# The sums of x1's second statistics ahead of A's low half on VectorE, in a two-layer graph network kernel

## The chip, the cores and the metric

The kernel runs on one core of a Trainium2 chip. The metric is the device time of one launch in microseconds. Five instruction streams work side by side and meet at semaphores: TensorE (PE in the profile, PEld its weight loads), VectorE (DVE), ScalarE (ACT), GpSimd (POOL) and SyncE (SP), which issues the DMAs.

## The reference, cut to what matters

There are 32 independent graphs; for each, x and adj are 256 x 256 in float32.

```
h   = relu(layernorm(x))
agg = (adj @ h) / max(rowsum(adj), 1e-6)
x1  = x + relu([h, agg] @ W.T)                  # first layer

h2  = relu(layernorm(x1))                       # "second statistics": mean and variance of x1's rows
H   = (adj != 0)                                # second layer, a hypergraph convolution applied twice
A   = H B^-1 H.T                                # B = column counts of H
Dn  = 1 / (H @ adj[0])                          # zero where the sum is zero
g   = relu(Dn * (A @ h2) @ W1.T + b1)
q   = layernorm(g) * gamma + beta, times W2.T
out = x1 + Dn * (A @ q) + b2 + h2
```

## The kernel before, in words

Everything is in float32 accuracy on a matmul unit fed with rounded operands: each operand X of a product is stored as a high half X_hi (rounded, written by ScalarE) and a low half X_lo = X - X_hi (a subtraction on VectorE or GpSimd), and a product is three matmuls: hi times hi, hi times lo, lo times hi. A 256-row operand lies in two chunks of 128 partitions, c = 0 and 1.

The graphs are software-pipelined. One call of `step(b)` on each engine works on several graphs at once: `done` is graph b-1, `b` itself, `first` is b+1, `ahead` is b+2, `far` is b+3, `next_` is b+4. The order of the work on each engine is written out by hand, as a list of calls in `step`. Engines wait only on semaphores; an engine's own stream is in order. A fill part runs the first round (round 0, graph g0 as `b` and g1 as `first`), a hardware loop runs four steps per turn, one more copy follows for the leftover steps, and a drain part ends the last graphs z0, z1, z2. A round takes about 14.5 us.

A round on TensorE is: `uT(b)` (12 matmuls of 256 columns: A times h2, transposed), `R(first)` (12), `A(first, 0)` (4), `hidden(b)` (12 of 512 columns, W1), `A(first, 1)` (4), `y_out(done)` (12), 8 transposes of g, `QV(ahead)` (12 of 512 columns, Wab) and `q_raw(b, 0)`, `q_raw(b, 1)` (24 of 256 columns, W2). Then the next round's `uT` follows. `uT` waits for the low half of h2 and both chunks of A's low half:

```
pe.wait_ge(h2_lo_ready, g.count(1))
pe.wait_ge(A_lo_ready, g.count(NC))
```

The chain that brings h2, for graph `first`, goes over four engines. VectorE makes x1 (`residual`), its statistics (`stats_2`: two `bn_stats`, one for each chunk) and their sums (`aggr_2`: two `bn_aggr`, which write mean and variance to mv2 and signal mv2_ready). GpSimd's `norm2` (four small operations: ve, nm, rstd, nmr) makes scale and bias from mv2. ScalarE's `h_2` writes h2, then it runs `V_high` and `Q_copy` of chunk 0 of `ahead`, then `h2_high` (tile h_hi). GpSimd's `h2_low` (tile h_lo) writes the low half and signals h2_lo_ready. The profile leaves out numbers in names, so h2 is printed as h, mv2 as mv, x1 as x.

The other thing VectorE does in that place is A's: TensorE leaves A for chunk c in PSUM (ps_A[c], 256 columns, and in column 256 the sum for D). ScalarE copies it to A_hi. VectorE's `A_low` before the change takes the column of D (a 128x1 maximum with a tiny constant) and subtracts for A_lo. `H_T(ahead)` makes the 0/1 matrix of the next graph and its counts, `count_1` clamps the counts, `gT_low` writes the low half of the transposed g, for which `q_raw` waits. `D_rec` and `D_n` make Dn from D.

Of the kernel before, what the change touches and what calls it, by code (L numbers as in the profile page):

```python
# [48 lines left out]
def gnn_two_layers_kernel(nc, x, xT, adjT, WabT, W1T, b1, gamma, beta, W2T, b2, out):  # L49
# [16 lines left out]
    NC, HC = N // P, HID // P  # L66
# [8 lines left out]
    with ExitStack() as ctx:  # L75
# [56 lines left out]
        g = sb("g", [P, NC, HID])  # L132
# [90 lines left out]
        g0, g1, g2, g3, g4 = (Graph(0, k, B) for k in range(5))  # L223
        z0, z1, z2 = (Graph(0, B - 3 + k, B) for k in range(3))
# [470 lines left out]
        def _(dve):  # L695
# [22 lines left out]
                dve.scalar_tensor_tensor(out=g[:, c, :], in0=ps_w1(g_)[c][:, :], scalar=Dn[g_.slot4][:, c:c + 1],  # L718
                                         in1=b1_bc[:, :], op0=ALU.mult, op1=ALU.add).then_inc(conv1_ready, 1)

            def A_low(g, c):
                dve.wait_ge(A_hi_ready, g.count(NC, c + 1))
                dve.tensor_scalar(D[:, c:c + 1], ps_A[c][:, N:N + 1], TINY, None, ALU.max)
                dve.tensor_tensor(A_lo[g.slot4][:, c, :], ps_A[c][:, 0:N],
                                  A_hi[g.slot4][:, c, :].bitcast(F32), ALU.subtract).then_inc(A_lo_ready, 1)

# [86 lines left out]
            def aggr_2(g):  # L813
                for c in range(NC):
                    i = dve.bn_aggr(mv2[:, c, :], stats2[:, c, :])
                i.then_inc(mv2_ready, 1)

            def H_T(g):
                dve.wait_ge(adj_loaded[g.slot], g.dma_count())
                if g.plus(-1).exists:  # L820
                    dve.wait_ge(A_ready, g.plus(-1).count(NC))
                for c in range(NC):
                    i = dve.tensor_scalar(HT[:, c, :], adjT_s[g.slot][:, c, :], 0.0, None, ALU.not_equal,
                                          ALU.add, accum_out=cnt[:, c:c + 1])
                i.then_inc(HT_ready, 1)

            def count_1(g):
                dve.wait_ge(HT_ready, g.count(1))
                dve.tensor_scalar(cnt1[:, :], cnt[:, :], 1.0, None, ALU.max).then_inc(cnt1_ready, 1)
# [18 lines left out]
            def gT_low(g, c):  # L848
                low_half(gT_hi_ready, g.count(NC, c + 1), gT_lo[:, c, :, :], ps_gT[c], gT_hi[:, c, :, :], gT_lo_ready)
# [16 lines left out]
            def step(b):  # L866
                done, first, ahead, next_ = b.plus(-1), b.plus(1), b.plus(2), b.plus(4)
                if ahead.exists:
                    centre_xT(ahead)
                if b.exists:  # L870
                    uT_low(b)
                if first.exists:
                    degrees(first)
                if done.exists:
                    dve.wait_ge(rstd3_ready, done.count(1))
                    final_q(done, 0)
                if first.exists:
                    deg_rec(first)
                if done.exists:
                    final_q(done, 1)  # L880
                if first.exists:
                    aggregate(first)
                if b.exists:
                    dve.wait_ge(Dn_ready, b.count(1))
                    conv1(b, 0)
                if ahead.exists:
                    hT_low(ahead)
                if b.exists:
                    conv1(b, 1)
                if first.exists:  # L890
                    residual(first)
                    stats_2(first)
                    dve.wait_ge(stats2_ready, first.count(1))
                    A_low(first, 0)
                    aggr_2(first)
                if ahead.exists:
                    H_T(ahead)
                if ahead.exists:
                    count_1(ahead)
                if b.exists:  # L900
                    gT_low(b, 0)
                if first.exists:
                    A_low(first, 1)
                if done.exists:
                    final_y(done)
                if b.exists:
                    gT_low(b, 1)
                if ahead.exists:
                    B_e(ahead)
                if next_.exists:  # L910
                    stats_1(next_)
                if first.exists:
                    D_rec(first)
                if next_.exists:
                    aggr_1(next_)
                if ahead.exists:
                    V_low(ahead, 0)
                if first.exists:
                    D_n(first)
                if ahead.exists:  # L920
                    Be_low(ahead)
                    V_low(ahead, 1)

            def fill():
                stats_1(g0)
                aggr_1(g0)
                centre_xT(g0)
                hT_low(g0)
                wab_low(0)
                wab_low(1)  # L930
                stats_1(g1)
                aggr_1(g1)
                H_T(g0)
                count_1(g0)
                B_e(g0)
                Be_high(g0)
                Be_low(g0)
                V_low(g0, 0)
                V_low(g0, 1)
                centre_xT(g1)  # L940
                stats_1(g2)
                hT_low(g1)
                aggr_1(g2)
                degrees(g0)
                deg_rec(g0)
                aggregate(g0)
                residual(g0)
                stats_2(g0)
                dve.wait_ge(stats2_ready, 1)
                aggr_2(g0)  # L950
                A_low(g0, 0)
                A_low(g0, 1)
                stats_1(g3)
                aggr_1(g3)
                H_T(g1)
                count_1(g1)
                D_rec(g0)
                B_e(g1)
                h2_low(g0)
                D_n(g0)  # L960
                Be_high(g1)
                V_low(g1, 0)
                Be_low(g1)
                V_low(g1, 1)
                B_low(g1)
                uT_low(g0)
                centre_xT(g2)
                degrees(g1)
                deg_rec(g1)
                aggregate(g1)  # L970
                dve.wait_ge(rows_loaded, 16 * (1 + NC))
                dve.wait_ge(Dn_ready, 1)
                conv1(g0, 0)
                hT_low(g2)
                conv1(g0, 1)
                residual(g1)
                stats_2(g1)
                H_T(g2)
                dve.wait_ge(stats2_ready, 2)
                aggr_2(g1)  # L980
                A_low(g1, 0)
                count_1(g2)
                gT_low(g0, 0)
                A_low(g1, 1)
                gT_low(g0, 1)
                B_e(g2)
                stats_1(g4)
                h2_low(g1)
                aggr_1(g4)
                D_rec(g1)  # L990
                V_low(g2, 0)
                D_n(g1)
                Be_low(g2)
                V_low(g2, 1)
# [23 lines left out]
            def drain():  # L1018
                uT_low(z1)
                degrees(z2)  # L1020
                dve.wait_ge(rstd3_ready, z0.count(1))
                final_q(z0, 0)
                deg_rec(z2)
                final_q(z0, 1)
                aggregate(z2)
                dve.wait_ge(Dn_ready, z1.count(1))
                conv1(z1, 0)
                residual(z2)
                stats_2(z2)
                dve.wait_ge(stats2_ready, z2.count(1))  # L1030
                aggr_2(z2)
                conv1(z1, 1)
                A_low(z2, 0)
                A_low(z2, 1)
                D_rec(z2)
                gT_low(z1, 0)
                D_n(z2)
                h2_low(z2)
                gT_low(z1, 1)
                final_y(z0)  # L1040
                uT_low(z2)
                dve.wait_ge(rstd3_ready, z1.count(1))
                final_q(z1, 0)
                final_q(z1, 1)
                dve.wait_ge(Dn_ready, z2.count(1))
                conv1(z2, 0)
                conv1(z2, 1)
                stats_3(0)
                dve.wait_ge(stats3_ready, 1)
                gT_low(z2, 0)  # L1050
                aggr_3(0)
                stats_3(1)
                dve.wait_ge(stats3_ready, 2)
                gT_low(z2, 1)
                aggr_3(1)
                final_y(z1)
                final_q_last(0)
                q_low(0)
                final_q_last(1)
                q_low(1)  # L1060
                final_y_last(0)
                final_y_last(1)
# [242 lines left out]
```

## Time and profile before

| | |
|---|---|
| median of 3 runs | 492.81 us (492.75 to 492.89) |
| the profiled execution's own time | 492.43 us |
| its span in the trace | 490.3 us |
| TensorE busy | 479.9 us, 98% |
| VectorE busy | 424.6 us, 87% |
| ScalarE busy | 382.4 us, 78% |
| GpSimd busy | 322.1 us, 66% |

The span runs from the first to the last instruction that the trace shows; the device time is 2.1 us more. A busy share is an average over the span. In the rows below, a number in square brackets at the end of a row is idle time of that engine just before the instruction, and what ended it. Matmuls overlap, so what counts on TensorE is the distance from one start to the next, not the duration of one.

### The profile page before, as it was taken

How to read it: one execution, taken by the hardware profiler on the slowest of the kernel's cores; microseconds unless marked ns; L12 is line 12 of the kernel's file. 1: busy time of each engine (PE TensorE's matmuls, PEld its weight loads, DVE VectorE, ACT ScalarE, POOL GpSimd, SP SyncE). 2: the span in 40 equal slices, each digit the busy share in tenths (PEclk: the TensorE clock that was granted, in tenths of full speed). 3: DMA queues.
4: the chain of work that ended last, by engine and by line, in shares of the span. 5: the costliest groups of instructions: out<-in, count | busy, mean ns of one | idle time of the engine just before them, and what ended most of it. 6: DMA issues, size and time to landing. Idle time of an engine off the chain costs nothing.

```text
span 490.3 us, 10961 instructions
## 1 busy us (share of the span) xinstructions
PE 479.9 (98%) x3256; PEld 442.8 (90%) x3256; DVE 424.6 (87%) x1327; ACT 382.4 (78%) x992; POOL 322.1 (66%) x505
## 2 busy tenths in 40 slices
PE   7899999999999999999999999999999999999986
PEld 7788989999999999999999999999999999999975
DVE  5888888998888898888898888899888889888875
ACT  3867887877888877888877788787788787788762
POOL 3686766667766667766666876666776666776533
PEclk9999999999999999999999999999999999999999
DMA  8534543344543344553334554334454334540001
GB/s 274 156 34 76 97 93 83 48 92 75 96 93 91 63 63 75 96 95 91 71 54 79 92 96 92 76 50 91 76 96 93 91 58 70 78 75 23 23 23 43
DMA packets 48725, 39.75 MB, mean 81 GB/s; under 512 B 10816, under 2 KB 48064, under 8 KB 48704
## 3 DMA queue, kind: packets, MB, share of 16 engines
q1 hardware_dynamic: 48704, 39.50, 42.4%
q8 instruction: 10, 0.16, 0.1%
q14 instruction: 11, 0.09, 0.1%
HBM read 27.27 MB, written 8.39 MB: 73 GB/s over the span
## 4 chain that ended last, share of the span: by engine, by line
PE 90%; DVE 4%; ACT 2%; issue 1%; DMA 1%; POOL 1%; SPq 0%; DVEq 0%; POOLq 0%; ACTq 0%
PE bank L1071 79%; PE bank L1168 5%; PE bank L1134 3%; PE bank L1128 3%; DMA WabT_raw<-WabT 1%; DVE g L718 1%; DVE x L803 0%; ACT g L541 0%; DVE stats L810 0%; ACT h L557 0%; DVE hT_lo L738 0%; DVE Wab_lo L698 0%; POOL rstd L361 0%; DVE gT_lo L703 0%; POOL h_lo L372 0%
## 5 line engine op out<-in xcount | busy, mean ns | idle before, releaser
L372 POOL TENSOR_TENSOR h_lo<-h,h_hi 128x512 fp32r<-128x512 f32 x29 | 37.6, 1296 | 71.0 <-ACT h_hi L563 71.0
L1071 PE MATMUL bank<-W_hi,gT_hi 128*128 128x256 f32 x256 | 72.4, 283 | 1.0 <-DVE gT_lo L703 1.0
L1071 PE MATMUL bank<-W_lo,gT_hi 128*128 128x256 f32 x256 | 72.4, 283 | 0.0
L1071 PE MATMUL bank<-W_hi,gT_lo 128*128 128x256 f32 x256 | 72.4, 283 | 0.0
L541 ACT ACTIVATE g<-g 128x512 f32<-128x512 f32 x64 | 40.5, 632 | 22.5 <-DVE g L718 22.0
L525 ACT ACTIVATE gT_hi<-bank 128x512 fp32r<-128x512 f32 x64 | 38.4, 601 | 24.0 <-PE bank L1168 24.0
L1071 PE MATMUL bank<-Wab_hi,hT_hi 128*128 128x512 f32 x128 | 53.3, 416 | 0.5 <-DVE Wab_lo L698 0.5
L703 DVE TENSOR_TENSOR uT_lo<-bank,uT_hi 128x512 fp32r<-128x512 f32 x32 | 22.1, 692 | 36.0 <-ACT uT_hi L529 36.0
L718 DVE SCALAR_TENSOR_TENSOR g<-bank,Dn,b_bc 128x512 f32<-128x512 f32 x64 | 48.0, 750 | 6.0 <-PE bank L1071 3.7
L1071 PEld LDWEIGHTS bank<-W_hi,gT_hi 128*128 128x128 f32 x256 | 49.0, 191 | 2.8 <-issue 1.4
L557 ACT ACTIVATE h<-x,nmr,rstd 128x256 f32<-128x256 f32 x64 | 35.0, 594 | 21.1 <-POOL nmr L363 21.1
L1071 PE MATMUL bank<-Wab_lo,hT_hi 128*128 128x512 f32 x128 | 50.5, 395 | 0.0
L1071 PE MATMUL bank<-W_hi,uT_hi 128*128 128x512 f32 x128 | 50.4, 394 | 0.0
L1071 PE MATMUL bank<-Wab_hi,hT_lo 128*128 128x512 f32 x128 | 50.4, 394 | 0.0
L1071 PE MATMUL bank<-W_hi,uT_lo 128*128 128x512 f32 x128 | 50.3, 393 | 0.0
L1071 PEld LDWEIGHTS bank<-W_lo,gT_hi 128*128 128x128 f32 x256 | 49.0, 191 | 1.3
L1071 PE MATMUL bank<-W_lo,uT_hi 128*128 128x512 f32 x128 | 49.8, 389 | 0.0
L1071 PEld LDWEIGHTS bank<-W_hi,gT_lo 128*128 128x128 f32 x256 | 49.0, 191 | 0.0
L533 ACT ACTIVATE q_hi<-q 128x256 fp32r<-128x256 f32 x64 | 26.8, 418 | 25.0 <-DVE q L713 20.6
L353 POOL TENSOR_TENSOR q_lo<-q,q_hi 128x256 fp32r<-128x256 f32 x62 | 44.8, 744 | 1.6 <-ACT q_hi L533 1.6
L568 ACT ACTIVATE squares<-g,nmean 128x512 f32<-128x512 f32 x62 | 44.3, 724 | 0.0
L703 DVE TENSOR_TENSOR gT_lo<-bank,gT_hi 128x512 fp32r<-128x512 f32 x64 | 43.6, 681 | 0.8 <-ACT gT_hi L525 0.7
(132 smaller groups left out, 1756.0 us busy)
## 6 DMA issues: line engine op xcount, KB each, us to landing
x_s<-x SPq DMA_DIRECT2D x32, 256.0 KB, 2.9
xT_s<-xT SPq DMA_DIRECT2D x32, 256.0 KB, 3.1
adjT_s<-adjT SPq DMA_DIRECT2D x32, 256.0 KB, 2.7
out<-y SPq DMA_DIRECT2D x31, 256.0 KB, 2.2
mean_bc<-mean_row SPq DMA_DIRECT2D x29, 128.0 KB, 6.3
WabT_raw<-WabT SPq DMA_DIRECT2D x2, 256.0 KB, 5.2
W2T_raw<-W2T SPq DMA_DIRECT2D x1, 512.0 KB, 5.7
W1T_raw<-W1T SPq DMA_DIRECT2D x1, 512.0 KB, 6.9
```

Source lines behind the costliest of these rows:

```text
L353: pool.tensor_tensor(q_lo[:, c, :], q[:, c, :], q_hi[:, c, :].bitcast(F32), ALU.subtract).then_inc(q_lo_ready, 1)
L372: pool.tensor_tensor(h2_lo[:, :, :], h2[:, :, :], h2_hi[:, :, :].bitcast(F32), ALU.subtract).then_inc(h2_lo_ready, 1)
L525: act.activation(gT_hi[:, c, :, :], ps_gT[c], ACT.Copy).then_inc(gT_hi_ready, 1)
L533: act.activation(q_hi[:, c, :], q[:, c, :], ACT.Copy).then_inc(q_hi_ready, 1)
L541: act.activation(g[:, c, :], g[:, c, :], ACT.Relu, accum_out=gsum[:, c:c + 1]).then_inc(g_ready, 1)
L557: i = act.activation(h2[:, c, :], x1[:, c, :], ACT.Relu, scale=rstd2[:, c:c + 1], bias=nmr2[:, c:c + 1])
L568: i = act.activation(squares[:, c, :], g[:, c, :], ACT.Square, scale=HID ** -0.5, bias=nmean3[:, c:c + 1], accum_out=var3[:, c:c + 1])
L703: dve.tensor_tensor(out_, whole, hi.bitcast(F32), ALU.subtract).then_inc(lo_ready, 1)
L718: dve.scalar_tensor_tensor(out=g[:, c, :], in0=ps_w1(g_)[c][:, :], scalar=Dn[g_.slot4][:, c:c + 1], in1=b1_bc[:, :], op0=ALU.mult, op1=ALU ...
L1071: i = pe.matmul(out_[:, 0:rhs.shape[-1]], lhsT, rhs, start=n == 0, stop=n == len(pairs) - 1)
L1128: pe.matmul(ps_A[c][:, 0:N + 2], HT[:, e, part(c)], B_hi[:, e, :], start=e == 0, stop=False)
L1168: i = pe.transpose(ps_gT[c][:, o, :], g[:, c, part(o)], ident[:, :])
```

## The change

`A_low` is split in two: `D_column` holds the wait on A_hi_ready and the D column, `A_low` only the subtraction. In `step`, and in the fill part for g1, the two operations of `aggr_2(first)` now stand between the D column of chunk 0 and A's low half of chunk 0. For g1 the fill part had `H_T(g2)` ahead of `aggr_2(g1)`; there it now stands behind `A_low(g1, 0)`, as in `step`. For g0 in the fill part and z2 in the drain part the same two operations are issued in the same order as before.

```
-            def A_low(g, c):
+            def D_column(g, c):
                 dve.wait_ge(A_hi_ready, g.count(NC, c + 1))
                 dve.tensor_scalar(D[:, c:c + 1], ps_A[c][:, N:N + 1], TINY, None, ALU.max)
+
+            def A_low(g, c):
                 dve.tensor_tensor(A_lo[g.slot4][:, c, :], ps_A[c][:, 0:N],
                                   A_hi[g.slot4][:, c, :].bitcast(F32), ALU.subtract).then_inc(A_lo_ready, 1)
...
                     dve.wait_ge(stats2_ready, first.count(1))
+                    D_column(first, 0)
+                    aggr_2(first)
                     A_low(first, 0)
-                    aggr_2(first)
                 if ahead.exists:
                     H_T(ahead)
...
                 if first.exists:
+                    D_column(first, 1)
                     A_low(first, 1)
...
                 stats_2(g1)
-                H_T(g2)
                 dve.wait_ge(stats2_ready, 2)
+                D_column(g1, 0)
                 aggr_2(g1)
                 A_low(g1, 0)
+                H_T(g2)
                 count_1(g2)
                 gT_low(g0, 0)
+                D_column(g1, 1)
                 A_low(g1, 1)
```

On VectorE, in a step of the loop, from the statistics of x1 to A's low half of chunk 1, before (L810 are the statistics, L815 the sums, L723 the column of D, L823 is `H_T`):

```order
L810 BN_STATS stats<-x 128x6 x2
L723 TENSOR_SCALAR D<-bank 128x1
L724 TENSOR_TENSOR A_lo<-bank,A_hi 128x256
L815 BN_AGGR mv<-stats 128x2 x2
L823 TENSOR_SCALAR HT,cnt<-adjT_s 128x256 x2
L829 TENSOR_SCALAR cnt<-cnt 128x2
L703 TENSOR_TENSOR gT_lo<-bank,gT_hi 128x512
L723 TENSOR_SCALAR D<-bank 128x1
L724 TENSOR_TENSOR A_lo<-bank,A_hi 128x256
```

The same place in the changed kernel, where the lines from A's low half on have moved down by two:

```order
L812 BN_STATS stats<-x 128x6 x2
L723 TENSOR_SCALAR D<-bank 128x1
L817 BN_AGGR mv<-stats 128x2 x2
L726 TENSOR_TENSOR A_lo<-bank,A_hi 128x256
L825 TENSOR_SCALAR HT,cnt<-adjT_s 128x256 x2
L831 TENSOR_SCALAR cnt<-cnt 128x2
L703 TENSOR_TENSOR gT_lo<-bank,gT_hi 128x512
L723 TENSOR_SCALAR D<-bank 128x1
L726 TENSOR_TENSOR A_lo<-bank,A_hi 128x256
```

The two sums and the low half of chunk 0 have changed places; everything behind them stands where it stood. In the fill part, for g1 as `first` and g2 as `ahead`, VectorE's order before was:

```order
L810 BN_STATS stats<-x 128x6 x2
L823 TENSOR_SCALAR HT,cnt<-adjT_s 128x256 x2
L815 BN_AGGR mv<-stats 128x2 x2
L723 TENSOR_SCALAR D<-bank 128x1
L724 TENSOR_TENSOR A_lo<-bank,A_hi 128x256
L829 TENSOR_SCALAR cnt<-cnt 128x2
```

There it is now as in the loop:

```order
L812 BN_STATS stats<-x 128x6 x2
L723 TENSOR_SCALAR D<-bank 128x1
L817 BN_AGGR mv<-stats 128x2 x2
L726 TENSOR_TENSOR A_lo<-bank,A_hi 128x256
L825 TENSOR_SCALAR HT,cnt<-adjT_s 128x256 x2
L831 TENSOR_SCALAR cnt<-cnt 128x2
```

The 0/1 matrix of g2 has moved behind A's low half, directly in front of the count that reads its result. The order on the other four engines is the same.

## Rows read from the trace of the kernel before

**Rows 1.** The page: busy time by engine, and the chain that ended last.

```profile
PE 479.9 (98%) x3256; PEld 442.8 (90%) x3256; DVE 424.6 (87%) x1327; ACT 382.4 (78%) x992; POOL 322.1 (66%) x505
...
PE 90%; DVE 4%; ACT 2%; issue 1%; DMA 1%; POOL 1%; SPq 0%; DVEq 0%; POOLq 0%; ACTq 0%
```

**Rows 2.** Waits of all engines: us in total, times, longest.

```profile
POOL h_lo L372 <- ACT h_hi L563: 71.0, 29, 2.4
...
POOL ve L358 <- DVE mv L815: 27.8, 31, 1.9
...
ACT h L557 <- POOL nmr L363: 21.1, 31, 1.8
```

**Rows 3.** Timeline of TensorE at uT's start, three rounds: start, us, instruction.

```profile
242.02 0.37 PE L1071 MATMUL bank<-A_hi,h_hi 128*128 128x256 f32 x1
242.23 0.28 PE L1071 MATMUL bank<-A_lo,h_hi 128*128 128x256 f32 x1
...
256.63 0.28 PE L1071 MATMUL bank<-A_hi,h_hi 128*128 128x256 f32 x1
256.75 0.28 PE L1071 MATMUL bank<-A_lo,h_hi 128*128 128x256 f32 x1
...
271.16 0.35 PE L1071 MATMUL bank<-A_hi,h_hi 128*128 128x256 f32 x1
```

**Rows 4.** Timeline of the weight loads in front of uT, same first two rounds.

```profile
242.00 0.19 PEld L1071 LDWEIGHTS bank<-A_hi,h_hi 128*128 128x128 f32 x1
...
256.52 0.19 PEld L1071 LDWEIGHTS bank<-A_hi,h_hi 128*128 128x128 f32 x1
```

**Rows 5.** Timeline of GpSimd: norm2's first operation, h2's low half, two rounds.

```profile
236.81 0.20 POOL L358 TENSOR_TENSOR ve<-mv,eps_ln 128x2 f32<-128x2 f32 x1 [0.86 <-DVE mv L815]
...
240.65 1.29 POOL L372 TENSOR_TENSOR h_lo<-h,h_hi 128x512 fp32r<-128x512 f32 x1 [2.45 <-ACT h_hi L563]
...
255.18 1.30 POOL L372 TENSOR_TENSOR h_lo<-h,h_hi 128x512 fp32r<-128x512 f32 x1 [2.45 <-ACT h_hi L563]
```

**Rows 6.** Weight loads around the first losing round, and TensorE at the last.

```profile
66.69 0.19 PEld L1071 LDWEIGHTS bank<-W_hi,gT_lo 128*128 128x128 f32 x1
67.13 0.19 PEld L1071 LDWEIGHTS bank<-A_hi,h_hi 128*128 128x128 f32 x1 [0.25 <-POOL h_lo L372]
...
358.69 0.37 PE L1071 MATMUL bank<-A_hi,h_hi 128*128 128x256 f32 x1
```

**Rows 7.** Timeline of VectorE at the place of the change, and its second A_lo.

```profile
236.09 0.16 DVE L723 TENSOR_SCALAR D<-bank 128x1 f32<-128x1 f32 x1
236.17 0.41 DVE L724 TENSOR_TENSOR A_lo<-bank,A_hi 128x256 fp32r<-128x256 f32 x1
236.50 0.24 DVE L815 BATCH_NORM_AGGREGATE mv<-stats 128x2 f32<-128x6 f32 x2
236.65 0.39 DVE L823 TENSOR_SCALAR_CACHE_REDUCE HT<-adjT_s 128x256 fp32r<-128x256 f32 x1
...
238.16 0.41 DVE L724 TENSOR_TENSOR A_lo<-bank,A_hi 128x256 fp32r<-128x256 f32 x1
```

**Rows 8.** Timeline of ScalarE in that round: h2 and its high half.

```profile
238.24 1.09 ACT L557 ACTIVATE h<-x,nmr,rstd 128x256 f32<-128x256 f32 x2 [0.67 <-POOL nmr L363]
...
239.95 0.62 ACT L563 ACTIVATE h_hi<-h 128x512 fp32r<-128x512 f32 x1
```

**Rows 9.** Timeline of GpSimd in the fill part, g1's norm2.

```profile
31.46 1.29 POOL L406 TENSOR_TENSOR y<-y,h 128x512 f32<-128x512 f32 x1
32.70 0.20 POOL L358 TENSOR_TENSOR ve<-mv,eps_ln 128x2 f32<-128x2 f32 x1
```

**Rows 10.** The weight load of q_raw in that round.

```profile
238.93 0.19 PEld L1071 LDWEIGHTS bank<-W_hi,gT_hi 128*128 128x128 f32 x1
```

**Rows 11.** Timeline of VectorE: Dn, and the next round's uT_lo.

```profile
241.31 0.66 DVE L733 SCALAR_TENSOR_TENSOR Dn<-D,Drec 128x2 f32<-128x2 f32 x1
...
244.36 0.69 DVE L703 TENSOR_TENSOR uT_lo<-bank,uT_hi 128x512 fp32r<-128x512 f32 x1 [1.09 <-ACT uT_hi L529]
```

**Rows 12.** Dn over the whole span: duration ns min/median/max.

```profile
L733 DVE SCALAR_TENSOR_TENSOR Dn<-D,Drec x32: 149/658/667, 22.7 to 470.9; 128x2 f32<-128x2 f32 x32
```

More of the change, by code:

```diff
@@ L719, in conv1, with D_column, A_low @@
                                          in1=b1_bc[:, :], op0=ALU.mult, op1=ALU.add).then_inc(conv1_ready, 1)
-            def A_low(g, c):
+            def D_column(g, c):
                 dve.wait_ge(A_hi_ready, g.count(NC, c + 1))
                 dve.tensor_scalar(D[:, c:c + 1], ps_A[c][:, N:N + 1], TINY, None, ALU.max)
+            def A_low(g, c):
                 dve.tensor_tensor(A_lo[g.slot4][:, c, :], ps_A[c][:, 0:N],
@@ L893, in step @@
                     dve.wait_ge(stats2_ready, first.count(1))
+                    D_column(first, 0)
+                    aggr_2(first)
                     A_low(first, 0)
-                    aggr_2(first)
                 if ahead.exists:
@@ L902, in step @@
                 if first.exists:
+                    D_column(first, 1)
                     A_low(first, 1)
@@ L950, in fill @@
                 aggr_2(g0)
-                A_low(g0, 0)
-                A_low(g0, 1)
+                for c in range(NC):
+                    D_column(g0, c)
+                    A_low(g0, c)
                 stats_1(g3)
@@ L977, in fill @@
                 stats_2(g1)
-                H_T(g2)
                 dve.wait_ge(stats2_ready, 2)
+                D_column(g1, 0)
                 aggr_2(g1)
                 A_low(g1, 0)
+                H_T(g2)
                 count_1(g2)
                 gT_low(g0, 0)
+                D_column(g1, 1)
                 A_low(g1, 1)
@@ L1032, in drain @@
                 conv1(z1, 1)
-                A_low(z2, 0)
-                A_low(z2, 1)
+                for c in range(NC):
+                    D_column(z2, c)
+                    A_low(z2, c)
                 D_rec(z2)
```

## The prediction, made before the run

> **What bounds the kernel now.** I read the page first: TensorE is busy 98% of the span and the chain that ended last is 90% TensorE [rows 1]. So only what makes TensorE start something later than it could can be won, and the page's busy share says that there is little of it. The waits come next. The ones on the path of the change look large: GpSimd waits 27.8 us in 31 rounds for VectorE's sums, ScalarE 21.1 us for GpSimd's nmr, GpSimd 71.0 us for h2's high half [rows 2]. They are waits of engines that are not the bound and count for nothing in themselves. What the reader is to ask is whether the end of that chain, h2's low half, is what TensorE starts `uT` on.
>
> The timeline of TensorE shows it. From one `uT` to the next the starts are 14.61 us apart (242.02 to 256.63), then 14.53 (256.63 to 271.16) [rows 3]. The longer round has its excess at one place: from the first to the second matmul of `uT` it is 0.21 us at 242.02, and 0.12 at 256.63 [rows 3]. The weight load explains it. At 242.00 the load starts 0.06 after h2's low half ended on GpSimd (240.65 + 1.29 = 241.94); in the next round the low half ends at 255.18 + 1.30 = 256.48 and the load goes at 256.52, which is the cadence of the loads before it [rows 4, 5]. So h2's low half comes just late in one round and just in time in the next, with about 0.09 us between the two. Walking through all rounds, I find the stretched first matmul in eleven: at 67.14 (its load at 67.13), and then in every second round, ten times, from 96.36 to 358.69 [rows 6]. From 373 on no round has it. The first of the eleven is worse: its load comes 0.44 us after the load before it, where 0.12 is the cadence, and the trace names h2's low half [rows 6].
>
> **What there is to win at that place.** Ten rounds lose the 0.085 us by which their length exceeds the other (14.61 against 14.53, rounded; the start-to-start of the two matmuls says 0.09) [rows 3]: 0.85 us. The eleventh loses 0.44 - 0.12 = 0.32 us [rows 6]. Together 1.17 us. A twelfth stretched start stands at 37.40, in the fill part, and is dealt with below.
>
> **The change, part by part.** *The sums earlier.* Before, the column of D starts at 236.09, A's low half at 236.17, the first sum at 236.50, `H_T` at 236.65 [rows 7]. The low half thus holds the sums back by 236.50 - 236.17 = 0.33 us; the two sums take 0.15 us of the queue. Now the sums should start at 236.17, end 0.24 later at 236.41 and A's low half start at about 236.32. mv2 is ready 0.33 us earlier.
>
> *Does the 0.33 us arrive?* Link by link. GpSimd idled 0.86 us before its first operation on mv2 [rows 5], so it can take all 0.33. ScalarE idled 0.67 us before h2 [rows 8], so it takes it as well: h2 at 237.91 instead of 238.24. Behind it stand `V_high` and `Q_copy` of chunk 0, whose matmuls are the first half of QV; then h2's high half, now at 239.95 [rows 8], then at 239.62. GpSimd waited 2.45 us for it [rows 5]. h2's low half then ends at 241.61 instead of 241.94, and the weight load that wants to go at about 241.91 (0.09 before 242.00) finds it done with 0.30 us to spare. The need in an ordinary losing round is 0.09, so even a third of the shift is enough. In the round at 67.13 the need is 0.32, and the shift of 0.33 is just enough; this is the one term that can fall short.
>
> *A's low half later.* Chunk 0 moves from 236.17 to 236.32. TensorE waits for both chunks, and chunk 1 still starts at 238.16 and ends at 238.57 [rows 7], because the four operations ahead of it are the same. `q_raw`, the first reader, has its weight load at 238.93 [rows 10]: 0.36 us of cover. Cost nothing; without the cover each 0.1 us beyond it would cost 2.8 us over 28 rounds.
>
> *`H_T`, `count_1`, `gT_low` in the loop.* Same place, same time: nothing.
>
> *The fill part.* There `aggr_2(g1)` moves ahead of `H_T(g2)` and comes earlier still. But GpSimd was busy with y until 31.46 + 1.29 = 32.75 and went to mv directly behind it, with no idle time [rows 9]. Nothing is won for g1, so the stretched start at 37.40 stays. `H_T` and the count that reads it now stand together, with no other operation between them; the low half of g0's transposed g comes later by that gap and the two operations moved in front, an estimate of 0.2 us from the 0.15 of the two sums and 0.08 of the column [rows 7]. TensorE can lose at most that once, and it stops anyway before `uT` of g1, so I take nothing, and keep 0.2 us as the upper end. g0 and z2 are issued as before.
>
> *The sum.* 492.43 (the profiled execution's own time, 2.1 us above its span) - 1.17 = 491.26; that execution was 0.38 under the median, so against the median 492.81 - 1.17 = **491.64 us**, 0.24% less.
>
> **A rule weighed against a row.** Dn is an operation on 128x2 values that takes 0.15 us at best and 0.66 at the median [rows 12]. At 241.31 it ends at 241.97, right behind h2's low half on GpSimd at 241.94 [rows 5, 11]. So an earlier low half also shortens Dn by up to 0.33 us in each round: 0.33 x 28 = 9.2 us less on VectorE. In the Trainium skill, the page SBUF — State Buffer, section "Who interferes with whom", says that a VectorE instruction with two SBUF inputs and a GpSimd instruction that reads SBUF exclude each other for the whole instruction. The trace agrees: Dn has two inputs in SBUF and ends 0.03 us behind GpSimd. On the time, the row decides: VectorE idles 1.09 us before the next uT_lo, until ScalarE has TensorE's result [rows 11]. The 0.33 us turns that idle time into 1.42 us. If VectorE were the bound, the sum would be 492.8 - 9.2 = 483.6; with that wait I give it almost nothing.
>
> **Rivals.**
> *Part of the gain only (no measurable change).* 0.2% of the median, 0.99 us, is about what a measurement of this kernel can tell from no change, and the forecast is only 0.2 us beyond it. If the round at 67.13 keeps its loss, because the sums need 0.32 of 0.33 us there or because the fill part disturbs it, 0.85 is left: 491.96. For it: that round is one of a kind, and the gain hangs on hundredths. Against it: the lateness is the same chain's.
> *Another wait takes the place (no change).* Something else that TensorE needs at `uT` or right behind is ready no sooner, and the loss stays: 492.8. Against it: the rounds from 373 on and every second one before run at 14.53 with everything else as it is, so no other wait is late at that pace.
> *More than the forecast.* The unprofiled executions are 0.38 us slower than the profiled one. If they lose at `uT` in every one of 28 rounds, 28 x 0.085 + 0.32 - 0.085 = 2.6 us comes back: 490.2. Nothing in one profile speaks for or against it.
> *Slower.* In the new order the small operations stretch on VectorE: the sums read what the statistics have only just written, and A's low half no longer runs under the column of D. It decides from the point at which chunk 1 of A's low half is later than its 0.36 us of cover. The farthest stretch in the trace is Dn's, 0.66 - 0.15 = 0.51 us [rows 12]: 0.51 - 0.36 = 0.15 us in 28 rounds is 4.2 us, 497.0 without the gain. Against it: Dn is held by GpSimd, which in this place runs only operations on 128x2 values, and the starts of 236.09 and 236.17 show that an operation goes 0.08 us behind the column.
>
> **How the numbers follow.** The forecast case gets 0.60; its own range is 491.3 to 491.9, and I put 0.50 of it beyond 0.99 us and 0.10 within. Part of the gain 0.22, another wait 0.07: both within 0.2%. More than the forecast 0.05, faster; the VectorE bound is a small part of that. Slower 0.06. Faster 0.55, same 0.39, slower 0.06. The range reaches down over half of the larger gain, to 491.0, and up past the partial gain to 492.5; beyond it are the greater part of the slower case, part of another wait, and half of the larger gain.
>
> **What would show it.** In the changed kernel's trace the first two matmuls of every `uT` from the loop on should start 0.12 us apart, the rounds be 14.53 long, and the load at 67 come 0.12 behind the one before. The sums should start 0.08 behind the column of D, GpSimd's wait for mv should fall by some 9 us (0.33 in 28 rounds) and its wait for h2's high half stay at 2.45; Dn should shrink towards 0.33 us; VectorE's wait before uT_lo should grow to about 1.4. The prediction is wrong if `uT` still starts stretched, if a new stretch appears in front of `q_raw` (A's low half late), or if the rounds get longer than 14.53 elsewhere.

## The result, and the profile after

The changed kernel takes 490.85 us (median of 6 runs, 490.77 to 491.33) where the kernel before took 492.85 beside it (6 runs, 492.74 to 493.2): ratio 0.9958, 95% interval [0.9949, 0.9968], 2.0 us faster. In a second comparison it was 490.88 against 492.31, 1.4 us faster. The forecast of 491.64 had the direction, and the mechanism of most of the gain; the time is 0.15 us below its range. The profiled execution took 490.80 us, with a span of 488.7, against 492.43 and 490.3 before: 1.6 us less, and this is what the two traces can account for.

The page of the changed kernel, as in [rows 1]:

```profile
PE 478.8 (98%) x3256; PEld 442.2 (90%) x3256; DVE 416.4 (85%) x1327; ACT 382.0 (78%) x992; POOL 323.3 (66%) x505
...
PE 93%; DVE 3%; ACT 1%; issue 1%; POOL 0%; DVEq 0%; POOLq 0%; ACTq 0%
```

VectorE is 8.2 us less busy, and the time is only 1.6 us shorter: most of those 8.2 us were never on the path. Where the 1.6 us came from is read on TensorE's timeline, by the first `uT` matmul of a round (line 1079, which was 1071). First the kernel before, at rounds not shown so far:

```profile
52.36 0.28 PE L1071 MATMUL bank<-A_hi,h_hi 128*128 128x256 f32 x1
...
387.82 0.28 PE L1071 MATMUL bank<-A_hi,h_hi 128*128 128x256 f32 x1
...
402.35 0.28 PE L1071 MATMUL bank<-A_hi,h_hi 128*128 128x256 f32 x1
...
416.92 0.28 PE L1071 MATMUL bank<-A_hi,h_hi 128*128 128x256 f32 x1
...
460.56 0.30 PE L1071 MATMUL bank<-A_hi,h_hi 128*128 128x256 f32 x1
```

Then the changed kernel, with the second matmul too where it is the round of [rows 3]:

```profile
52.19 0.28 PE L1079 MATMUL bank<-A_hi,h_hi 128*128 128x256 f32 x1
...
241.03 0.28 PE L1079 MATMUL bank<-A_hi,h_hi 128*128 128x256 f32 x1
241.15 0.28 PE L1079 MATMUL bank<-A_lo,h_hi 128*128 128x256 f32 x1
...
255.56 0.28 PE L1079 MATMUL bank<-A_hi,h_hi 128*128 128x256 f32 x1
255.68 0.28 PE L1079 MATMUL bank<-A_lo,h_hi 128*128 128x256 f32 x1
...
458.93 0.28 PE L1079 MATMUL bank<-A_hi,h_hi 128*128 128x256 f32 x1
```

From 52 us on 28 rounds follow. Before they take 460.56 - 52.36 = 408.20 us, after 458.93 - 52.19 = 406.74: 1.46 us less. Ahead of them the changed kernel is 0.17 earlier; behind them both take the same. The 0.17 is not the change's: the first `uT` of all starts at 22.70 instead of 22.89, and in repeats of the two kernels it is the other way round, 22.82 (after) and 22.66 (before). The beginning of the fill part differs from one execution to the next: in the kernel before's profile the chain goes over a load (WabT_raw), in the changed kernel's it doesn't.

A round of the changed kernel lasts 14.52 or 14.53 throughout, and its first two matmuls are always 0.12 apart (241.03, 241.15), where before they were 0.21 apart in the losing rounds [rows 3]. At 14.527 a round, 28 rounds are 406.76. So before lost 408.20 - 406.76 = 1.44 us in the loop and after loses nothing. I call that difference the loop's excess below; it is the measure of every experiment, since it does not contain the fill part.

Of the excess, 1.17 us are the eleven stretched starts of the prediction. The rest sits in rounds that no wait marks: from 387.82 to 402.35 is 14.53, from 402.35 to 416.92 is 14.57, and neither of these two starts is stretched. The 0.04 us is lost in small pieces between `R` and the end of `hidden`. Some eight rounds of the kernel before have it. I call it the drift.

VectorE at the place of the change, in the round that starts `uT` at 226.51; its columns are as in [rows 7]:

```profile
235.01 0.16 DVE L723 TENSOR_SCALAR D<-bank 128x1 f32<-128x1 f32 x1
235.09 0.24 DVE L817 BATCH_NORM_AGGREGATE mv<-stats 128x2 f32<-128x6 f32 x2
235.25 0.39 DVE L726 TENSOR_TENSOR A_lo<-bank,A_hi 128x256 fp32r<-128x256 f32 x1
235.56 0.41 DVE L825 TENSOR_SCALAR_CACHE_REDUCE HT<-adjT_s 128x256 fp32r<-128x256 f32 x1
...
240.23 0.36 DVE L735 SCALAR_TENSOR_TENSOR Dn<-D,Drec 128x2 f32<-128x2 f32 x1
...
243.28 0.69 DVE L703 TENSOR_TENSOR uT_lo<-bank,uT_hi 128x512 fp32r<-128x512 f32 x1 [1.39 <-ACT uT_hi L529]
```

The sums go 0.08 behind the column, A's low half 0.16 behind them. GpSimd and ScalarE pass it on, as in [rows 5] and [rows 8]:

```profile
235.41 0.20 POOL L358 TENSOR_TENSOR ve<-mv,eps_ln 128x2 f32<-128x2 f32 x1 [0.73 <-DVE mv L817]
...
239.28 1.30 POOL L372 TENSOR_TENSOR h_lo<-h,h_hi 128x512 fp32r<-128x512 f32 x1 [2.45 <-ACT h_hi L563]
```

```profile
236.86 1.09 ACT L557 ACTIVATE h<-x,nmr,rstd 128x256 f32<-128x256 f32 x2 [0.28 <-POOL nmr L363]
...
238.57 0.62 ACT L563 ACTIVATE h_hi<-h 128x512 fp32r<-128x512 f32 x1
```

`norm2` starts 235.41 - 235.01 = 0.40 us behind the column, before 236.81 - 236.09 = 0.72 [rows 5, 7]: 0.32 earlier. h2's low half ends at 240.58, 14.07 us after the round's `uT` start; before it ended 14.37 to 14.52 after it, and 14.72 in the loop's first round.

The weight loads in front of `uT`, at the place of the round that lost most [rows 6], and in the round of the rows above:

```profile
66.48 0.19 PEld L1079 LDWEIGHTS bank<-W_hi,gT_lo 128*128 128x128 f32 x1
66.60 0.19 PEld L1079 LDWEIGHTS bank<-A_hi,h_hi 128*128 128x128 f32 x1
...
240.92 0.19 PEld L1079 LDWEIGHTS bank<-A_hi,h_hi 128*128 128x128 f32 x1
```

0.12 us lie between the first two, where before it was 0.44. The waits of the changed kernel answer to [rows 2]:

```profile
POOL h_lo L372 <- ACT h_hi L563: 71.1, 29, 2.5
DVE uT_lo L703 <- ACT uT_hi L529: 44.1, 32, 2.2
POOL ve L358 <- DVE mv L817: 25.1, 31, 1.9
ACT h L557 <- POOL nmr L363: 11.5, 31, 1.8
ACT uT_hi L529 <- PE bank L1079: 9.9, 30, 0.4
```

GpSimd's wait for the sums fell by 2.7 us only, and ScalarE's for nmr by 9.6.

### The profile page after: what moved, and what is told of

Same layout as the page of the kernel before. It is cut to its first block, busy times and chain, and to the rows that moved or that the text cites. A ratio compares the mean times of both kernels' runs of the same rounds, so it can differ in the third digit from the quotient of the medians.

```text
span 488.7 us, 10962 instructions
## 1 busy us (share of the span) xinstructions
PE 478.8 (98%) x3256; PEld 442.2 (90%) x3256; DVE 416.4 (85%) x1327; ACT 382.0 (78%) x992; POOL 323.3 (66%) x505
## 4 chain that ended last, share of the span: by engine, by line
PE 93%; DVE 3%; ACT 1%; issue 1%; POOL 0%; DVEq 0%; POOLq 0%; ACTq 0%
PE bank L1079 80%; PE bank L1176 5%; PE bank L1142 3%; PE bank L1136 3%; PE bank L1102 1%; DVE g L718 1%; ACT g L541 0%; DVE stats L812 0%; DVE x L805 0%; DVE gT_lo L703 0%; DVE hT_lo L740 0%; ACT h L557 0%; DVE q L1013 0%; DVE bank L796 0%; ACT q_hi L533 0%
## 5 line engine op out<-in xcount | busy, mean ns | idle before, releaser
L703 DVE TENSOR_TENSOR uT_lo<-bank,uT_hi 128x512 fp32r<-128x512 f32 x32 | 22.2, 692 | 44.1 <-ACT uT_hi L529 44.1
```

The lines of the kernel that those rows point to most:

```text
L703: dve.tensor_tensor(out_, whole, hi.bitcast(F32), ALU.subtract).then_inc(lo_ready, 1)
```

## The experiments

The forecast's theory, called the late low half here, is that h2's low half just misses the weight load of `uT`, and that each round in which it does loses 0.09 us. Its rival is that something else of the new order gave the time (the fill part, VectorE's shorter Dn, a wait elsewhere). Some expectations give letters of their own to their theories. The medians below are each set beside runs of the kernel before on the same chip; the sets are not all on one chip.

**The two kernels again.** No edit. The kernel before first.

> The kernel before, unchanged, for a second profile of it. Theory A (the profiled execution of before was a lucky one, and other executions lose at the start of uT in more rounds): same time as before, ratio 1.000 within 0.0003, and a profiled execution nearer to 492.8 us with more than eleven stretched starts of uT, or the same 14.53-us rounds stretched elsewhere. Theory B (every execution loses as the one shown, and the 0.8 us more come from somewhere else in the change): again eleven stretched starts worth 1.17 us.

492.54 against 492.50 (ratio 0.9999 [0.999, 1.0008]), excess 1.50. Eleven starts are stretched in its loop too, ten of them at every second round; the drift stands in other rounds than in the first profile. The loss belongs to the kernel and not to one execution. The changed kernel:

> The changed kernel, unchanged, beside the runs of before that the delayed ones below share. The trace of before loses 1.44 us in the 28 rounds of the loop, of which 0.28 us are no stretched starts. If that is the whole gain, the ratio is 0.9970 (1.45 us) within 0.0006; if the first comparison's 2.0 us are real, 0.9958.

490.88 against 492.31, ratio 0.9971 [0.9962, 0.9981], excess -0.01. The gain is 1.43 us here and 2.0 in the first comparison, and the difference between them is the kernel before's: its median went from 492.08 to 492.85 over all sets of runs, while the changed kernel's moved by 0.03 between its two.

**The loop's part alone.** In the fill part the old order for g1.

```
                 stats_2(g1)
+                H_T(g2)
                 dve.wait_ge(stats2_ready, 2)
-                D_column(g1, 0)
                 aggr_2(g1)
+                D_column(g1, 0)
                 A_low(g1, 0)
-                H_T(g2)
                 count_1(g2)
```

> The change in step alone; the fill part has H_T(g2) ahead of the sums of g1 as before. If all of the gain is made in the loop: ratio 0.9958 to 0.9961, 490.8 to 491.0 us. If the fill part's new order gives the 0.8 us that the prediction missed: about 491.6 us.

490.99 against 492.50, ratio 0.9969 [0.9957, 0.9981], excess -0.01. The whole gain is there.

**The fill part alone.** In `step` the old order.

```
                     D_column(first, 0)
-                    aggr_2(first)
                     A_low(first, 0)
+                    aggr_2(first)
```

> The new order for g1 in the fill part alone; the loop is as before. If the fill part gives nothing, as the prediction says: 492.6 to 493.0 us, same. If it gives what the prediction missed: about 492.0 us.

491.92 against 492.50, ratio 0.9986 [0.9977, 0.9995], excess 1.11. This is a miss. The loop's first round is 14.53 us long where it was 14.78, and the start at 67 us is in cadence. Five starts are stretched where eleven were, but most rounds have the drift. The parts don't add up: 1.5 and 0.6 us alone make 1.4 together, since there is nothing left to win when no start is late.

What the fill part's order reaches in the loop is VectorE's first product with Dn (g) of that first round. The kernel before, then this one:

```profile
57.72 0.75 DVE L718 SCALAR_TENSOR_TENSOR g<-bank,Dn,b_bc 128x512 f32<-128x512 f32 x1 [0.49 <-PE bank L1071]
```

```profile
57.23 0.75 DVE L718 SCALAR_TENSOR_TENSOR g<-bank,Dn,b_bc 128x512 f32<-128x512 f32 x1
```

It starts 57.72 - 52.36 = 5.36 us behind `uT` before and 57.23 - 52.26 = 4.97 here. So it is in every trace: 5.32 to 5.38 with a wait of 0.47 to 0.50 in the four with the fill part's old order, 4.97 to 5.13 without a wait in all others. The low half of that round ends 0.35 us earlier with it. Why the fill part's order makes this wait, the traces don't show.

**The same lateness cured elsewhere.** VectorE's old order throughout; on ScalarE h2's high half goes ahead of the copy of Q.

```
                     V_high(ahead, 0)
-                    Q_copy(ahead, 0)
                 if first.exists:
                     h2_high(first)
+                if ahead.exists:
+                    Q_copy(ahead, 0)
```

> VectorE as before; on ScalarE h2's high half stands ahead of the copy of Q of chunk 0, so h2's low half is ready 0.35 us earlier by another way. If the lateness of h2's low half at the start of uT is all that the change cures: the same gain, 490.8 to 491.1 us, uT's starts unstretched. If it is VectorE's queue (the sums' place, Dn) that matters: less than half of that gain, 492.0 us or more, or slower since V's low half gets its Q later.

491.05 against 492.50, ratio 0.9968 [0.9956, 0.998], excess 0.12, all of it in one of the first rounds. Its ScalarE, one round:

```profile
222.69 1.09 ACT L557 ACTIVATE h<-x,nmr,rstd 128x256 f32<-128x256 f32 x2 [0.58 <-POOL nmr L363]
223.69 0.45 ACT L510 ACTIVATE V_hi<-bank,rstd 128x256 fp32r<-128x256 f32 x1
224.05 0.62 ACT L563 ACTIVATE h_hi<-h 128x512 fp32r<-128x512 f32 x1
224.57 0.46 ACT L516 ACTIVATE Q<-bank,rstd 128x256 f32<-128x256 f32 x1
```

And its matmuls of the two high halves in `uT`, four a round, from the loop's second round on here and from the third in the kernel before (busy ns of one: least, median, most; then first and last start):

```profile
L1072 PE MATMUL bank<-A_hi,h_hi x108: 277/280/280, 66.6 to 445.5; 128*128 128x256 f32 x108
```

```profile
L1071 PE MATMUL bank<-A_hi,h_hi x104: 277/280/370, 81.8 to 447.1; 128*128 128x256 f32 x104
```

None above 0.28 is left, where in these rounds of the kernel before the longest took 0.37. VectorE's order is the old one here. So it is h2's lateness that costs, whoever makes it, and the rival has nothing left in the loop beyond the 0.12 us of that one round. Both cures together:

> The changed kernel with h2's high half also ahead of the copy of Q on ScalarE: h2's low half 0.35 us earlier still. If the place of uT is cured already, nothing in the loop: rounds of 14.53, 490.7 to 491.1 us. If earliness still pays: 490.4 us or less.

490.91 against 492.08, ratio 0.9977 [0.9968, 0.9986], excess -0.01 in the loop. h2's low half now ends 13.7 us after `uT` instead of 14.07, and that buys nothing more.

**The slack spent again.** The changed kernel with one, two and three more 128x2 operations in `norm2`, which write a tile that nobody reads.

```
+        spare = sb("spare", [P, 8])
         ve2, nm2, rstd2,
...
                 pool.tensor_tensor(ve2[:, :], mv2[:, :, 1], eps_ln[:, :], ALU.add)
+                for k in range(n):
+                    pool.tensor_tensor(spare[:, 2 * k:2 * k + 2], mv2[:, :, 0], neg_one[:, :], ALU.mult)
```

> The changed kernel with one more 128x2 operation on GpSimd in norm2, 0.15 us of delay for h2's low half. Its end was 14.07 us after the start of uT, and 14.37 is the latest that costs nothing. Lateness theory: the end moves to 14.22, no cost, same as the changed kernel within 0.1 us. Rival (any lengthening of the chain counts, since engines are coupled round by round): 28 x 0.15 = 4 us slower.

> Two such operations, 0.30 us: the end at 14.37, at the edge. Lateness theory: between 0 and 1.5 us above the changed kernel, and rounds of 14.55 to 14.57 us in which the matmuls drift without a wait appear again, if it is the edge that makes them. If they belong to VectorE's old order, they stay away.

> Three, 0.45 us: the end 0.15 past the edge in every round. Lateness theory: uT starts stretched in every round and each costs about 0.15 us, 28 x 0.15 = 4.2 us, near 495 us, slower than before.

| extra operations | median (before 492.31) | ratio | excess | stretched | low half ends, us after uT |
|---|---|---|---|---|---|
| 1 | 492.40 | 1.0003 [0.9994, 1.0013] | 1.11 | none | 14.26 |
| 2 | 493.15 | 1.0017 [1.0008, 1.0027] | 1.48 | 5 | 14.40 to 14.48 |
| 3 | 497.63 | 1.0108 [1.0093, 1.0124] | 5.53 | all 28 | 14.64 to 14.68 |

One round of the third, TensorE and then GpSimd:

```profile
200.40 0.39 PE L1082 MATMUL bank<-A_hi,h_hi 128*128 128x256 f32 x1
200.62 0.28 PE L1082 MATMUL bank<-A_lo,h_hi 128*128 128x256 f32 x1
```

```profile
199.04 1.30 POOL L375 TENSOR_TENSOR h_lo<-h,h_hi 128x512 fp32r<-128x512 f32 x1 [2.45 <-ACT h_hi L566]
```

The low half ends at 200.34, 0.06 ahead of the matmul, and the first two matmuls are 0.22 apart. The third is what the theory of the late low half says. The first is not: 1.11 us lost, no start stretched, and every round 14.57 long. Something in this kernel costs 0.04 us in all rounds, though h2 is in time.

**What makes the drift?** Four kernels put one small piece of work in one other place of the changed kernel, each with the same spare tile (6 to 8 words a partition): a GpSimd operation ahead of `w_low`, one ahead of `h2_low` (behind its wait), two ScalarE copies ahead of `B_high`, and a `bn_stats` at the end of VectorE's round.

```
+                pool.tensor_tensor(spare[:, 0:2], neg_one[:, :], neg_half[:, :], ALU.mult)
                 if ahead.exists:
                     w_low(ahead)
...
                 if first.exists and done.exists:
+                    pool.wait_ge(h2_hi_ready, first.count(1))
+                    pool.tensor_tensor(spare[:, 0:2], neg_one[:, :], neg_half[:, :], ALU.mult)
                     h2_low(first)
...
+                for k in range(2):
+                    act.activation(spare[:, 2 * k:2 * k + 2], eps_ln[:, :], ACT.Copy)
                 if ahead.exists:
                     B_high(ahead)
...
                     V_low(ahead, 1)
+                dve.bn_stats(spare[:, :], b1_bc[:, 0:F])
```

> One way to split delay1, in which every round of the loop is 14.57 us instead of 14.53 with no stretched start: from R to the middle of hidden the matmuls drift by 0.04 us without a wait. Here only GpSimd's last four operations of a round (w_low and the two on y, and q's low half) come 0.15 us later; h2's low half, ScalarE and VectorE stay. If their place beside R makes the drift: rounds of 14.57, 28 x 0.04 = 1.1 us, about 492.0 us. Else 14.53 and 490.9 us.

> Here only h2's low half on GpSimd is 0.15 us later, and with it Dn, V's low half of chunk 1 and the centring of x transposed on VectorE; ScalarE's part of the round stays. If VectorE's place makes the drift: rounds of 14.57 and about 492.0 us. If lateness alone counts, nothing, since the low half ends at 14.22 against 14.37: 490.9 us.

> Here only ScalarE's writing of B's high half is 0.2 us later (two small copies in front of it), ending near 1.49 after uT's start instead of 1.29, still before the copy of uT at 1.62. If ScalarE's place makes the drift: rounds of 14.57 and about 492.0 us. Else 490.9 us.

> The changed kernel with one more statistics operation of 0.33 us at the end of VectorE's round, where the shortened Dn had given back as much. If that time is worth nothing, as the prediction says: 490.9 us, and VectorE's wait before uT's low half shrinks from 1.42 to about 1.1 us. If the gain beyond the predicted 1.17 us came from VectorE's freed time: 491.3 us or more.

Against 492.58: 492.22, 492.08, 492.02 and 492.11, ratios 0.9993 [0.9983, 1.0003], 0.9992 [0.9982, 1.0001], 0.9988 [0.9978, 0.9998] and 0.9990 [0.998, 1.0], and the excess 1.10, 1.11, 1.10, 1.11. Four places on three engines and one answer: not the work, but what they share, the tile. So the tile without any instruction, and the operation ahead of `h2_low` with the tile allocated last, behind `y`, where it moves no other:

```
+        spare = sb("spare", [P, 8])
         ve2, nm2, rstd2,
```

> The changed kernel with one unused tile of 32 bytes per partition put among the others, where the four delayed kernels and the one with a filler have theirs; no instruction is added. If the place of the later tiles in memory makes TensorE's drift of 0.04 us a round: rounds of 14.57, about 492.0 us. If an added instruction does it: 14.53 and 490.9 us.

> The kernel with h2's low half 0.15 us later, its spare tile now allocated behind all others, so that no other tile moves. Memory theory: rounds of 14.53 and the changed kernel's time, 490.9 us, since the low half still ends before 14.37. Instruction theory: 14.57 and 492.0 us.

The unused tile alone: 492.10 against 492.08, ratio 1.0000 [0.999, 1.0009], excess 1.11. It takes back the whole gain. Two starts of `uT` in it:

```profile
183.33 0.28 PE L1080 MATMUL bank<-A_hi,h_hi 128*128 128x256 f32 x1
...
197.90 0.28 PE L1080 MATMUL bank<-A_hi,h_hi 128*128 128x256 f32 x1
```

14.57 us, no stretched start. The 0.04 us are made up otherwise than in the kernel before, as the first matmul of `q_raw` shows, here and then in the kernel before's round of 402.35:

```profile
195.06 0.28 PE L1080 MATMUL bank<-W_hi,gT_hi 128*128 128x256 f32 x1
```

```profile
414.05 0.28 PE L1071 MATMUL bank<-W_hi,gT_hi 128*128 128x256 f32 x1
```

From `uT` to there it is 195.06 - 183.33 = 11.73 us here, 414.05 - 402.35 = 11.70 in the kernel before and 11.65 in the changed kernel (226.51 to 238.16); `q_raw` then takes 2.84 here and 2.87 in the other two. So the tile makes rounds as long as the drifting ones, but not the same loss.

The added operation with the tile at the end: 490.86 against 492.08, ratio 0.9976 [0.9966, 0.9986], excess -0.01, though the low half ends at 14.2. In these kernels the 0.04 us a round come from where the tiles lie in SBUF, and the instruction costs nothing. The `bn_stats` that takes up VectorE's freed time costs nothing beyond the tile either (1.11 with it, 1.11 without), so that time was worth nothing. With the delays set against this kernel's 1.11, one operation costs 0, two 0.37, three 4.42. Two of them with the tile at the end:

> The changed kernel with two more 128x2 operations in norm2 (0.30 us), the spare tile allocated behind all others. h2's low half ends near 14.37 after uT's start, the edge. Lateness theory: a few stretched starts, as in delay2 against spare_only (0.4 us in the loop). If the drift of 0.04 us in some rounds of the kernel before also comes with the edge, some rounds here are 14.55 to 14.57 without a stretched start, and the loop's excess is up to 1.5 us; if it belongs to VectorE's old order, all unstretched rounds are 14.53.

491.66 against 492.16, ratio 0.9991 [0.9982, 1.0], excess 0.31: five rounds of 14.59 and no drift in the others, with the low half at 14.33 to 14.40. So this much lateness doesn't bring the drift along. It is a little less than the kernel before's: the low half ends 0.19 to 0.20 us ahead of the next `uT` here, and 0.15 to 0.17 ahead in the kernel before's unstretched rounds (256.63 - 256.48 [rows 3, 5]). Lateness of just that size wasn't tried alone.

**The other direction.** The same unused tile, 64 bytes a partition instead of 32.

```
+        spare = sb("spare", [P, 16])
         ve2, nm2, rstd2,
```

> The changed kernel with one unused tile of 64 instead of 32 bytes per partition at the same place. If it is the later tiles' address modulo 64 bytes that counts: rounds of 14.53, 490.9 us. If any shift does it: 14.57 and 492.0 us.

487.19 against 492.16, ratio 0.9903 [0.9888, 0.9918]. The expectation missed: this is the fastest kernel of the study, 3.7 us faster than the changed kernel, by a tile that nothing touches; the 28 rounds take 403.01 us for 406.74. Its rounds are 14.39 long:

```profile
195.98 0.28 PE L1080 MATMUL bank<-A_hi,h_hi 128*128 128x256 f32 x1
...
210.38 0.28 PE L1080 MATMUL bank<-A_hi,h_hi 128*128 128x256 f32 x1
```

The 0.14 us a round are gone from `q_raw`. The first and the sixth of its matmuls, in this kernel and then in the changed one:

```profile
193.25 0.28 PE L1080 MATMUL bank<-W_hi,gT_hi 128*128 128x256 f32 x1
...
193.82 0.28 PE L1080 MATMUL bank<-W_hi,gT_lo 128*128 128x256 f32 x1
```

```profile
238.16 0.28 PE L1079 MATMUL bank<-W_hi,gT_hi 128*128 128x256 f32 x1
...
238.75 0.28 PE L1079 MATMUL bank<-W_hi,gT_lo 128*128 128x256 f32 x1
```

Five distances take 0.57 us here and 0.59 there. Over the 24 of a round that is 2.73 us instead of 2.87, with the same instructions in the same order and no wait shown in either.

**One in the fill part.** The changed kernel with y of g0 ahead of `w2_low` on GpSimd.

```
                 x1_b2(g0)
-                w2_low()
                 y_part(g0)
+                w2_low()
                 norm2(g1)
```

> The changed kernel; on GpSimd in the fill part y_part of g0 stands ahead of the low half of W2, so that GpSimd is free for g1's norm2 about 0.5 us earlier. Theory: the 0.35 us that TensorE loses before uT of g1 (0.24 before it and 0.11 in its first matmul) goes: 490.5 us, better than the changed kernel. Rival: W2's low half comes late for q_raw of g0 and the time is the same or 0.3 us worse.

490.38 against 492.08, ratio 0.9965 [0.9951, 0.9978], about 0.5 us less than the changed kernel. The same 0.5 us stands in the trace: from the first `uT` of all to the one at 52 us it is 28.98 us instead of 29.49. GpSimd's `norm2` of g1 starts at 32.17 here and at 32.51 in the changed kernel, and the stretched start of the fill part is gone. That is more than the 0.35 us that the expectation gave it.

## Why the prediction was wrong, by its steps

**What failed: two terms of the sum.** The forecast is 492.43 - 1.17 + 0.38 = 491.64. The measured time is 490.85, 0.79 us less.

The first term is the loss that was there to win. The prediction counted the stretched starts, eleven of them, and took 1.17 us for all that could come back. It measured 1.46 us. The missing 0.29 are rounds with the drift, which show no stretched start and no wait. One subtraction would have found them: 408.20 for the 28 rounds, less 28 times the 14.53 that the prediction itself names as the undisturbed round, is 1.4 us. The prediction knew the good round and compared only the places where it had seen a cause. With this term alone put right the sum is 491.35, which still lies within the range.

The second term, the larger one, is the step from the profiled execution to the median. The prediction kept the 0.38 us between the two as if the changed kernel had it too. It measured 0.05 (490.80 and 490.85): 0.33 us more of the 0.79. So the gain is 2.0 us between the medians and 1.6 between the profiled executions. The remaining 0.17 is the earlier start of the first `uT`, which comes out the other way round in the repeats: chance. What the kernel before loses in its other executions, the runs don't show; the profile of its repeat again has eleven stretched starts. In the repeat of the comparison the gain is 1.43 us, which is inside the 0.3 to 1.8 us that the range stands for below the median of 492.81. How far outside the first comparison fell is in part the luck of that set of runs.

**A term put at nothing: the fill part.** The prediction took nothing for it, since GpSimd is busy until `norm2` of g1. That holds for g1, but the new order there also takes away VectorE's wait in the loop's first round, and with it the loss at 67.13: alone it gives 0.6 us, and leaves an excess of 1.11. The loop's part alone cures that loss too, with the low half at 14.35 instead of 14.72 us after `uT`. In the changed kernel the 0.32 us have two cures, of which the prediction named one, so the sum doesn't show this miss.

**What held.** The sums start 0.08 us behind the column, and 0.32 of the forecast 0.33 us arrive at `norm2`. The low half ends 0.3 us earlier against `uT`. Every start is in cadence, also the one at 66.60, whose 0.32 us were the narrowest term. A's low half cost nothing. The fill part's stretched start stayed:

```profile
37.22 0.38 PE L1079 MATMUL bank<-A_hi,h_hi 128*128 128x256 f32 x1
```

The experiments give the slack that the change left, apart from what the moved tiles cost: with the low half ending 14.07, 14.2 or 14.26 us after `uT` the loop loses nothing, at 14.33 to 14.40 it loses 0.31 us, at 14.40 to 14.48 0.37, at 14.64 to 14.68 4.4. Counted back from the next `uT`, these are 0.46, 0.33, 0.30, 0.20, 0.16 and 0.05 to 0.13 us.

**Dn and the wait behind it.** Forecast towards 0.33 us, measured 0.36, and VectorE's wait before uT_lo 1.39 where 1.4 was forecast. VectorE got 8.2 us less busy (forecast 9.2), and the wait for uT_hi grew from 36.0 to 44.1 us: the gain turned into idle time of the same size, as the prediction said. Over all rounds:

```profile
L735 DVE SCALAR_TENSOR_TENSOR Dn<-D,Drec x32: 150/359/1290, 22.6 to 469.3; 128x2 f32<-128x2 f32 x32
```

The median of all 32 fell from 658 [rows 12] to 359. An earlier end of GpSimd's low half thus shortens an operation of VectorE. That is what the Trainium skill says of the two in the page SBUF — State Buffer, section "Who interferes with whom": a VectorE instruction with two SBUF inputs and a GpSimd instruction that reads SBUF exclude each other. The trace agrees: Dn ends at 240.59, 0.01 us behind GpSimd's low half at 240.58.

**A step of the reading that missed.** GpSimd's wait for the sums was to fall by some 9 us and fell by 2.7. The prediction took the work ahead of that wait as fixed. It moved too: GpSimd's `adj_lo` starts 6.86 us after `uT` instead of 7.15. The 9.6 us showed one link further on, at ScalarE's wait for nmr. It costs nothing, but a check by that wait alone would have called the mechanism false.

**The rivals.** "Another wait takes the place" and "slower" are out: no round is longer than 14.53. "Part of the gain only" is out with the load at 66.60. "More than the forecast" was given 0.05. It set out from the right 0.38 us, but made it a stretched start in every round; what the traces show is unmarked rounds and eleven stretched starts.

**What stays open.** Why the kernel before has the drift in some rounds with the very tile addresses of the changed kernel. It seems to go with h2's lateness, since h2's high half early removes it with VectorE's old order, but how it comes about isn't shown, and the spare tile doesn't reproduce it. It stood in all kernels with VectorE's old order in the loop but one (the one with h2's high half early), and in none with the new order and unmoved tiles. Which tile's address matters wasn't tried.

## What to carry to other kernels

When one round length is known to be undisturbed, multiply it by the count and subtract it from the whole before you add up causes: what is left over is loss that no wait marks. A result that comes just in time costs nothing, and one that comes a little late cost 0.06 to 0.16 us a round here, so find how much slack there is, and don't expect a second cure of the same lateness to pay. When an experiment adds a tile, run the tile alone beside it, since here its address alone moved the time by more than the change did.

## What the runs showed of the hardware

TensorE's pace depends on where the tiles lie. With an unused 32 bytes a partition ahead of the small tiles of `norm2` the round went from 14.53 to 14.57 us: 0.07 longer up to `q_raw`, 0.03 shorter in it. With 64 bytes it went to 14.39, all of it in `q_raw`, whose 256-column matmuls start every 0.114 us instead of 0.120. No wait shows it, only the starts. One kind of matmul with gT, from 100 to 400 us, first with 64 bytes and then in the changed kernel (busy us in total, mean ns of one, idle time before):

```profile
L1080 PE MATMUL bank<-W_lo,gT_hi 128*128 128x256 f32 x168 | 46.4, 276 | 0.0
```

```profile
L1079 PE MATMUL bank<-W_lo,gT_hi 128*128 128x256 f32 x166 | 47.0, 283 | 0.0
```

And a weight load that goes 0.09 us behind its place in the cadence (242.00 for about 241.91 [rows 4]) costs that 0.09 us in the round (14.61 for 14.53); the trace shows no wait for it, only a first matmul of 0.35 to 0.39 us instead of 0.28.
